# The second layer's cross attention of a four-layer decoder, rewritten with row and column tiles and its two sequences in turn

### What does this kernel compute?

```python
q = ln @ Wq.T                                     # ln: normalised latents, 512 x 128
kv = jnp.concatenate([xn @ Wkv.T, ln @ Wlkv.T], axis=1)   # 77 + 512 keys
k, v = (kv[..., :INNER], kv[..., INNER:])
q, k, v = (split_heads(q), split_heads(k), split_heads(v))    # 2 heads of 64
qn = rmsnorm(q, qn_g) * SCALE
kn = rmsnorm(k, kn_g)
attn = jnp.einsum('bhid,bhjd->bhij', qn, kn)
attn = jnp.where(full_mask[:, None, None, :], attn, -jnp.finfo(attn.dtype).max)
attn = jax.nn.softmax(attn, axis=-1)
out = jnp.einsum('bhij,bhjd->bhid', attn, v)
out = out.transpose(0, 2, 1, 3).reshape(b, m, INNER)
return out @ Wo.T + bo                            # then x = layernorm(x + this)
```

### Which lines change?

The block is written anew. The scores of the two heads are two products over 64 rows each (the queries' and keys' rows 0 to 63 and 64 to 127), and the padding is gone. The scores against the context are made once for a lane, for four tiles and two heads, and kept in SBUF. The queries are projected already turned; their norm is applied as the scale of the exponential. One maximum covers both heads; the exponential takes 512 and 77 columns separately. The turned probabilities of one head and 128 keys over all 512 tokens are the moving operand of the value products, whose results, already turned, fall into the lower and upper half of one PSUM bank. The reciprocal sums are spread over that shape by a product with the identity. Of the 20 turned blocks of both lanes ScalarE copies the even ones and VectorE the odd ones. Lane 0's blocks are placed between lane 1's scores, and the end of a lane (sum, normalisation, turning; a helper that other blocks use) runs for each lane by itself.

```diff
-                def scores(n):
-                    j, u, t, h = unit(n)
...
-                    q = qT[j][:, t * P:(t + 1) * P]
-                    pe.matmul(ps[j][:, 0, :], q, kT[j][:, h, 0:T], start=True, stop=True)
-                    pe.matmul(ps[j][:, 1, 0:CTX], q, kT[j][:, h, T:KEYS], start=True, stop=False)
-                    pe.matmul(ps[j][:, 1, 0:CTX], k.one16[:, :], mrow[j][:, :], start=False,
-                              stop=True).then_inc(S["scores"], 1)
...
-                    out = ps[j][:, 3, 2 * P:2 * P + DW]
-                    for b in range(NT):
-                        pe.matmul(out, pT[j][:, b * P:(b + 1) * P], V[j][:, b, h * DW:(h + 1) * DW],
-                                  start=(b == 0), stop=False)
-                    pe.matmul(out, pTc[j][:, :], ckv[j][:, D + h * DW:D + (h + 1) * DW], start=False,
-                              stop=True).then_inc(S["pv"], 1)
...
+        def item(j, t=None):
+            return j * (NT + 1) + (0 if t is None else t + 1)
+        def of_head(n, h):
+            return bank(2 * (1 - n % 2) + h)
+        def both_heads(n):
+            a = 2 * (1 - n % 2)
+            return k.psum[:, a:a + 2, :]
+        def kept(r):
+            return S["pT_odd" if r % 2 else "pT_even"], r // 2 + 1
+        def block(i):
+            return i // HEADS, i % HEADS, (P if i // HEADS < NT else CTX)
...
+                def project_turned(j):
+                    pe.matmul(bank(2 + j), w["xqkv2"][:, 0:D], XT[j], start=True, stop=True).then_inc(S["qT_ps"], 1)
...
+                def free(n):
+                    j, r = divmod(n - 2, NT + 1)
+                    if r == 0:
+                        pe.wait_ge(S["c_in"], j + 1)
+                    else:
+                        pe.wait_ge(S["exp"], j * NT + r)
+                def context_scores(j):
+                    n = item(j)
+                    if n >= 2:
+                        free(n)
+                    pe.wait_ge(S["kT"], j + 1)
+                    if j == 0:
+                        pe.wait_ge(S["qT"], 2)
+                        pe.wait_ge(S["mask"], 2)
+                    for h in range(HEADS):
+                        pe.matmul(of_head(n, h)[:, 0:NT * CTX], k.one16[:, :], rep(mrow[j][:, :], 1, NT), start=True, stop=False)
+                    for t in range(NT):
+                        for h in range(HEADS):
+                            rows = slice(h * DW, (h + 1) * DW)
+                            ins = pe.matmul(of_head(n, h)[:, t * CTX:(t + 1) * CTX], qT[j][rows, t * P:(t + 1) * P],
+                                            kT[j][rows, T:KEYS], start=False, stop=(t == NT - 1))
+                    ins.then_inc(S["c_ps"], 1)
+                def scores(j, t):
+                    n = item(j, t)
+                    if n >= 2:
+                        free(n)
+                    for h in range(HEADS):
+                        rows = slice(h * DW, (h + 1) * DW)
+                        ins = pe.matmul(of_head(n, h), qT[j][rows, t * P:(t + 1) * P], kT[j][rows, 0:T], start=True, stop=True)
+                    ins.then_inc(S["scores"], 1)
+                def turn_block(j, i):
+                    b, h, rows = block(i)
+                    r = 2 * BLOCKS * j + i
+                    if i == 0:
+                        pe.wait_ge(S["exp"], NT * (j + 1))
+                    if b == NT and h == 0:
+                        pe.wait_ge(S["exp_c"], NT * (j + 1))
+                    if r >= RING:
+                        pe.wait_ge(*kept(r - RING))
+                    elif i == 0:
+                        pe.wait_ge(S["kT"], 2)
+                    elif i == 2:
+                        pe.wait_ge(S["v"], 2)
+                    for t in range(NT):
+                        ins = pe.transpose(bank(4 + r % RING)[0:rows, t * P:(t + 1) * P], prob[j][:, t, h, b * P:b * P + rows],
+                                           w["ident"])
+                    ins.then_inc(S["pT_ps"], 1)
+                def weigh(j, b):
+                    if b == 0:
+                        pe.wait_ge(S["v"], 2)
+                        if j == 1:
+                            pe.wait_ge(S["attn"], 1)
+                    for h in range(HEADS):
+                        i = HEADS * b + h
+                        rows = block(i)[2]
+                        r = 2 * BLOCKS * j + i
+                        pe.wait_ge(*kept(r))
+                        values = V[j][:, b, h * DW:(h + 1) * DW] if b < NT else ckv[j][:, D + h * DW:D + (h + 1) * DW]
+                        ins = pe.matmul(bank(VALUES_BANK)[h * DW:(h + 1) * DW, :], values, pT[r % 4][0:rows, :],
+                                        start=(b == 0), stop=(b == NT))
+                    ins.then_inc(S["pv"], 1)
+                def blocks(j, b):
+                    if b < BLOCKS:
+                        turn_block(j, 2 * b)
+                        turn_block(j, 2 * b + 1)
+                    if b >= 1:
+                        weigh(j, b - 1)
+                def spread(j):
+                    pe.wait_ge(S["sums"], j + 1)
+                    if j == 0:
+                        pe.wait_ge(S["exp"], 2 * NT - 1)
+                    else:
+                        pe.wait_ge(S["spread"], 1)
+                    for t in range(NT):
+                        for h in range(HEADS):
+                            ins = pe.matmul(bank(SPREAD_BANK)[h * DW:(h + 1) * DW, t * P:(t + 1) * P],
+                                            total[j][:, t, h:h + 1].broadcast_to([P, DW]), w["ident"], start=True, stop=True)
+                    ins.then_inc(S["spread_ps"], 1)
...
                 project(0)
+                project_turned(0)
                 project(1)
+                project_turned(1)
+                project_values(0)
+                project_values(1)
+                turn_keys(0)
+                context_scores(0)
+                scores(0, 0)
+                scores(0, 1)
+                turn_keys(1)
+                scores(0, 2)
+                scores(0, 3)
+                context_scores(1)
+                scores(1, 0)
+                blocks(0, 0)
+                scores(1, 1)
+                blocks(0, 1)
+                scores(1, 2)
+                blocks(0, 2)
+                scores(1, 3)
+                blocks(0, 3)
+                blocks(0, 4)
+                spread(0)
+                blocks(0, 5)
+                blocks(1, 0)
+                project_out(0)
+                for b in range(1, BLOCKS + 1):
+                    if b == BLOCKS:
+                        spread(1)
+                    blocks(1, b)
+                    if b == 3:
+                        end.turn_x(pe, 0)
+                project_out(1)
+                end.turn_x(pe, 1)
...
+                def keep_context(j):
+                    act.wait_ge(S["c_ps"], j + 1)
+                    act.activation(prob[j][:, :, :, T:KEYS].rearrange("p t h n -> p h t n"),
+                                   both_heads(item(j))[:, :, 0:NT * CTX].rearrange("p h (t n) -> p h t n", t=NT),
+                                   ACT.Copy).then_inc(S["c_in"], 1)
+                def weights(j, t):
+                    u, n = j * NT + t, item(j, t)
+                    act.wait_ge(S["bias"], u + 1)
+                    for part in range(2):
+                        for h in range(HEADS):
+                            at = slice(0, T) if part == 0 else slice(T, KEYS)
+                            src = of_head(n, h) if part == 0 else prob[j][:, t, h, at]
+                            ins = act.activation(prob[j][:, t, h, at], src, ACT.Exp, bias=shift[j][:, t, h:h + 1],
+                                                 scale=ss[j][:, t, 0, h:h + 1], accum_out=sums[j][:, t, h, part:part + 1])
+                        ins.then_inc(S["exp" if part == 0 else "exp_c"], 1)
+                def keep_block(j, i):
+                    r, rows = 2 * BLOCKS * j + i, block(i)[2]
+                    act.wait_ge(S["pT_ps"], r + 1)
+                    if r >= 4:
+                        act.wait_ge(S["pv"], (r - 4) // 2 + 1)
+                    act.activation(pT[r % 4][0:rows, :], bank(4 + r % RING)[0:rows, :], ACT.Copy).then_inc(S["pT_even"], 1)
+                def keep_spread(j):
+                    act.wait_ge(S["spread_ps"], j + 1)
+                    if j == 1:
+                        act.wait_ge(S["attn"], 1)
+                    act.activation(factor[:, :], bank(SPREAD_BANK), ACT.Copy).then_inc(S["spread"], 1)
...
+                weights(0, 0)
+                weights(0, 1)
+                keep_keys(1)
+                weights(0, 2)
+                weights(0, 3)
+                keep_context(1)
+                weights(1, 0)
+                keep_block(0, 0)
+                weights(1, 1)
+                keep_block(0, 2)
+                weights(1, 2)
+                keep_block(0, 4)
+                weights(1, 3)
+                keep_block(0, 6)
+                keep_block(0, 8)
```

(222 more changed lines are left out.)

43 lines of the change are left out of this document (4 added, 39 removed).

### Where does the old version spend its time?

How to read it: one execution, slowest core, us unless ns; L and a number is a source line. 1 busy time by engine, 2 the same in 40 slices (tenths; PEclk the granted TensorE clock), 3 DMA queues, 4 the chain that set the end, 5 groups by cost and what they waited for, 6 DMA issues and landing times. The chain is left out here.

```text
span 847.1 us, 10753 instructions; the slowest of 8 cores (840.1 to 847.1 us)
## 1 busy us (share of the span) xinstructions
PE 665.5 (79%) x3613; PEld 471.2 (56%) x3615; DVE 488.6 (58%) x1417; ACT 323.3 (38%) x761; POOL 243.1 (29%) x278
## 2 busy tenths in 40 slices
PE   3688998499699879999659667777995697589763
PEld 2465454288467764555449646555775465347431
DVE  1866453255459988777481379535444556473255
ACT  2434444253244237777403232324442121225242
POOL 1961100110310034445360169313001435301030
PEclk9878999689787989999859865577997789599795
DMA  8302100000000007000000060006000110100000
GB/s 227 100 0 62 40 1 0 1 1 1 1 0 1 1 1 260 1 1 1 1 1 1 1 199 1 0 0 148 1 1 1 54 34 29 31 1 2 2 1 7
DMA packets 14139, 25.72 MB, mean 30 GB/s; under 512 B 2964, under 2 KB 11060, under 8 KB 13060
## 3 DMA queue, kind: packets, MB, share of 16 engines
q1 hardware_dynamic: 13348, 23.50, 9.8%
q0 software_dynamic: 736, 1.53, 0.6%
HBM read 20.23 MB, written 2.68 MB: 27 GB/s over the span
## 5 line engine op out<-in xcount | busy, mean ns | idle before, releaser
L303 POOL TENSOR_TENSOR stats<-stats,minus_half 128x4 f32<-128x4 f32 (+2 forms) x41 | 39.5, 994 | 275.5 <-DVE stats L277 124.8
L2214 POOL TENSOR_TENSOR prob<-prob,inv 128x385 f32<-128x385 f32 (+1 forms) x48 | 41.9, 872 | 44.1 <-DVE inv L2194 44.0
L1224 DVE TENSOR_REDUCE nmax<-psum 128x4 f32<-128x308 f32 x64 | 28.7, 474 | 27.5 <-PE psum L1050 25.7
L2081 PE MATMUL psum<-QK,XT 128*128 128x385 f32 (+1 forms) x96 | 41.5, 521 | 1.8 <-POOL prob L2208 1.4
L2105 PE MATMUL psum<-pT,in_L2w 128*128 128x512 f32 (+1 forms) x80 | 41.0, 601 | 0.0
L1610 PE MATMUL psum<-h_parts,signs 128*128 128x512 f32 x160 | 39.8, 403 | 0.7 <-ACT XT L462 0.7
L1184 ACT ACTIVATE in_L2w<-psum 128x512 f32<-128x512 f32 (+1 forms) x48 | 28.0, 595 | 32.2 <-PE psum L1082 31.9
L2186 DVE TENSOR_REDUCE nmax<-psum 128x5 f32<-128x385 f32 (+1 forms) x48 | 27.8, 578 | 16.3 <-PE psum L2081 16.3
L1652 DVE SCALAR_TENSOR_TENSOR h_parts<-psum,h_parts 128x512 fp32r<-128x512 f32 x32 | 21.1, 686 | 24.3 <-ACT h_parts L1633 24.3
L1610 PEld LDWEIGHTS psum<-h_parts,signs 128*128 128x128 f32 x160 | 30.4, 193 | 7.9 <-ACT XT L462 1.0
L2091 PEld LDWEIGHTS psum<-in_const,prob 128*128 128x128 f32 x160 | 20.1, 142 | 23.3 <-issue 16.9
(11 more groups left out here) (641 smaller groups left out, 1826.5 us busy)
## 6 DMA issues: line engine op xcount, KB each, us to landing
in_L2w<-in_L2w_dram SPq DMA_DIRECT2D x2, 2048.0 KB, 12.7
query_parts<-q_half SPq DMA_DIRECT2D x32, 64.0 KB, 2.0
in_L1wi<-in_L1wi_dram SPq DMA_DIRECT2D x1, 2048.0 KB, 9.5
in_L1wo<-in_L1wo_dram SPq DMA_DIRECT2D x1, 2048.0 KB, 16.2
in_L1wi<-b_rows SPq DMA_DIRECT2D x1, 2048.0 KB, 11.1
in_L<-in_L_dram SPq DMA_DIRECT2D x1, 1988.0 KB, 12.6
in_L<-in_L_dram SPq DMA_DIRECT2D x1, 1280.0 KB, 18.9
in_L<-in_L_dram SPq DMA_DIRECT2D x1, 1028.0 KB, 15.0
```

Source lines behind the costliest of these rows:

```text
L303: pool.tensor_tensor(st[j][0:n_rows, 0:tiles, 9], st[j][0:n_rows, 0:tiles, 8], k.half[0:n_rows, 0:tiles], ALU.pow).then_inc(S["ln_rs"], 1)
L1224: dve.tensor_reduce(nmax[j % 2][:, t, HG * g:HG * g + HG], bank(n % 2)[:, 0:SC].rearrange("p (h n) -> p h n", n=CTX), AX.X, ALU.max, negat ...
L2081: pe.matmul(scored(u), XT[j][:, t * P:(t + 1) * P], QK[:, FIRST[hg]:FIRST[hg + 1], j, :], start=True, stop=True).then_inc(S["scores"], 1)
L2214: pool.tensor_tensor(prob[u % R], prob[u % R], rep(inv[u % R], 2, CTX), ALU.mult).then_inc(S["norm"], 1)
```

### How long did it take before?

| what | before |
| --- | --- |
| median time of three runs | 848.3 us |
| time of the profiled execution | 848.9 us |
| its span on the slowest core (core 6) | 847.1 us |
| spans of all eight cores | 840.1 to 847.1 us |
| granted TensorE clock, mean of each die | 0.842 and 0.842 |
| the changed block on core 6 | 572.0 to 651.0 us |
| TensorE busy over the whole span | 79% |

### Did it help?

Faster: a run takes 1.3% less time than it did.

The changed kernel takes 837.9 us (median of four runs, 836.1 to 838.5) where the one before takes 848.4: a ratio of 0.987, interval 0.9851 to 0.9888. It is faster by 1.3%, inside 2%. The profiled execution took 836.13 us, its span on the slowest core (core 4) 834.3 us, at a mean granted clock of 0.840 and 0.835 on the two dies. The changed block takes 67.9 to 68.5 us on the eight cores where it took 79.0 to 79.5, so the whole difference lies in the block.

The account below looks back on a forecast made before the run. TensorE set the pace before; afterwards ScalarE was to lead the exponentials. Earlier entry, 25 us of exponentials, 16 of remaining steps and a 7.5 us end save 14 us, less 2 for the clock: 836 us, between 829 and 844.

Parts of the forecast that it names:

- Value products: TensorE in the block: 20 products of 512 columns in column halves take about 10 us where 16 units took about 16.
- Score products: TensorE in the block: if the row halves overlap as well, 16 products fall from about 17 us to 9.
- ScalarE to the front: Exponentials: TensorE needs only some 35 us, so ScalarE sets the pace with 20 us of work plus 5 of copies and waits.
- The items: ScalarE: eight, each two exponentials of 512 and two of 77 columns; 2.5 us each, 20 us in all.
- the copies between them and the waits: ScalarE during the exponentials: five copies and the waits for maxima add 5 us.
- The first exponential: Block entry: without the queries and half of the norm, it should start near 588.5 instead of 591.65.
- Seven steps of transposes and value products after the exponentials: TensorE after the weights end near 613.5: 1.85 us each, 13 us; spreading and projecting add 3.
- a unit's four transposes: TensorE in the units before the change: read as costing 0.42 us; the change keeps the transposes.
- One lane's end instead of two: End of the block: about 7.5 us where both lanes took 11.
- the sum ahead of the allowance: Whole block: it ends near 637 instead of 651, 14 us less, before anything is given back for the clock.
- The 2 us given back for the clock: Whole block: TensorE idles more between items, where its clock falls, so 2 us of the gain is given back.
- The strongest way to slower: Row halves don't overlap (8 us more) and the clock halves through the items, doubling some 15 us of products: 857 us.

### Why was the prediction right, and which sizes it missed?

The time was forecast at 836 us, between 829 and 844, and most likely within 2%; it is 837.9. The main cause is that two products run at once in TensorE's halves. With the same products over the whole array and nothing else changed, the block took 78.2 us instead of 68.3, and the kernel 0.9973 of the time before instead of 0.987: 9.9 of the 11.0 us that the block gained.

- Value products, forecast at 10 us from a block that already uses column halves: they took 10.7. Before, they took 22.3; the 16 us that the forecast set against its 10 left out 6.2 us of products with the context's values. Padded to 128 columns, alone, they made the block 7.1 us longer, 5.4 of it in the stretch where TensorE is busy for 15.5 of 16.2 us. This is the larger half of the gain. The Trainium skill's "TensorEngine Tiling (Array Packing)", section Theoretical Speedup, gives up to twice the rate for a dimension of 64; the trace has 15.0 us against 8.6 for sixteen products, 1.7 times.
- Score products, forecast to fall from 17 to 9 us if row halves overlap: they overlap (a pair takes 1.13 us at full clock) and fell from 18.2 to 10.9, more than 9 because two of the eight pairs ran at the half clock and took 2.08 us each. With the keys padded to 128 rows, alone, they took 17.6 us, but the block lost only 3.4: while scores are made ScalarE sets the pace.
- ScalarE to the front, 25 us for the exponentials: it took 26.6. The items themselves came out as forecast, some 2.4 us each for 2.5; the copies between them and the waits, forecast at 5 us together, came to 7.4, of which 4.3 (2.71 and 1.60) were two waits for a maximum. The first exponential came 17.2 us after the block's start and not 16.5.
- Seven steps of transposes and value products after the exponentials, with spreading and projecting, forecast at 16 us: the stretch took 16.2. The 0.42 us that the forecast read for a unit's four transposes was the line of their weight loads; the transposes themselves were busy for 0.66 us a unit (10.5 over 16 units). The sum of the steps came out all the same.
- One lane's end instead of two, forecast at 7.5 us after 11: it took 8.5. Putting both lanes' ends behind the last division cost the block 1.5 us.
- The step that missed: the sum ahead of the allowance said 14 us, and the profiled cores show 10.5 (68.5 instead of 79.0). It is 0.7 us at the entry, 1.6 in the exponentials, 0.2 in the products and 1.0 in the end. The 2 us given back for the clock brought the total near, but for another reason than the one given. The clock did fall, to 0.81 over the exponentials, and pairs of scores took 2.08 us; between 595.3 and 601.5 ScalarE went from one instruction to the next without waiting, so there it cost nothing that the trace shows. So the allowance covered for terms that were sized too low, and that the total came out within 2 us is in part luck.
- The strongest way to slower was row halves that don't overlap and a half clock through the items. The first didn't come; the second came, for some 9 us, and mostly under ScalarE's work.

What the rest of the change brought is small in sum: with the products over the whole array the block is 1.1 us shorter than before, though its entry is 1.9 us shorter (17.7 after 19.6) and its end 2.6 (8.6 after 11.2). The middle, 51.9 us after 48.2, gives most of that back. This is the worth of the rest with the halves undone; the halves without the rest weren't run, so how much of the 9.9 us needs the new order is open.

### What carries over to other kernels?

Where heads are 64 wide, look for two independent products that can stand in different rows or columns of the array; here sixteen value products took 8.6 us in halves and 15.0 over the whole array. Price such a halving by the stretch it stands in: with the context's products counted in, 8.3 us of TensorE's value products (19.0 instead of 10.7) were worth 7.1 us of the block, and 9.0 us of its score products (23.0 instead of 14.0) were worth 3.4, because ScalarE set the pace there. When parts are undone to measure them, add no work on other engines with it, or the added work is measured too: with values and keys both padded, the filling of zeros and its wake brought some 5 us ahead of the first exponential.

### What did the runs show of the hardware that was not expected?

A small VectorE operation can be held up until GpSimd is done with its work. With values and keys both padded, a scalar operation on 128x16 elements, 0.17 us elsewhere, took 3.03 us and ended at 581.79, when GpSimd's clearing ended (580.02 + 1.74). With the values alone padded it took 0.90 us and ended at 580.09, GpSimd's clearing at 580.06. The changed kernel has the same at its start, where it costs nothing, since the next VectorE work only began at 579.07. Timeline of the changed kernel:

```profile
574.05 2.49 POOL L3381 TENSOR_TENSOR X<-X,in_rows 128x512 f32<-128x512 f32 x2 [1.60 <-POOLq L2617]
...
574.14 4.13 DVE L3290 TENSOR_SCALAR mrow<-mask_row 1x77 bf16<-1x77 uint8 x2
...
576.48 1.75 POOL L3382 MEMSET in_L1wo<- 128x1980 f32 x1
```

The two mask rows took 4.13 us, until 578.27, where GpSimd was done at 578.23; in the kernel before they took 1.06, beside two clearings of 2.19 us together, so not every GpSimd operation holds them that long. A reduction ran beside GpSimd without it (1.22 us at 577.51 with both paddings, as elsewhere). The Trainium skill's "GPSIMD Engine Reference", section Architecture, says that GpSimd's ports to SBUF are shared with VectorE; these rows agree, with a wait of 2.9 us (3.03 less 0.17). That the shared ports are the cause was not tested by itself.

A TensorE that works faster may lose its clock. With the halves it was busy for 19.76 of 26.6 us over the exponentials at a granted clock of 0.81. With the keys padded, or with the products over the whole array, 0.94 was granted there; with the values alone padded, which left the scores in halves, 0.82. In the changed kernel TensorE had worked for 1.13 of the 4.0 us ahead of the fall (591.2 to 595.2).
